# Weight slices issued between the stores of new key rows, another order at the start, and window masks formed once

**Profiler page.** One profiled execution on the slowest core, in us unless ns is written; L12 is line 12 of the kernel. 1 busy time (PEld: TensorE's weight loads), 2 busy tenths in 40 slices (PEclk: granted clock), 3 DMA queues, 4 the chain that ended last, 5 costly groups with the idle time before them and its releaser, 6 DMA issues.

```text
span 449.7 us, 8833 instructions
## 1 busy us (share of the span) xinstructions
PE 397.6 (88%) x3498; PEld 307.9 (68%) x3498; DVE 244.3 (54%) x525; ACT 197.2 (44%) x578; POOL 168.4 (37%) x165
## 2 busy tenths in 40 slices
PE   0599679589898999998999999899999996999994
PEld 0477458356576777776887777678777774778872
DVE  3827297966846656655744455566444453343332
ACT  1243357756626454544544454465354452222121
POOL 5777103876765667665534344352000000000000
PEclk9999689999999999999999999999999998899999
DMA  8269512112211221121311111012000000100001
GB/s 266 63 204 371 223 53 74 34 33 67 62 42 43 68 69 38 43 67 47 91 48 26 37 34 48 23 53 65 2 2 0 1 1 0 48 1 1 0 0 47
DMA packets 16592, 26.93 MB, mean 60 GB/s; under 512 B 5216, under 2 KB 11832, under 8 KB 16552
## 3 DMA queue, kind: packets, MB, share of 16 engines
q0 software_dynamic: 7456, 12.97, 10.2%
q1 hardware_dynamic: 8780, 12.74, 8.3%
q10 hardware_dynamic: 316, 0.67, 0.5%
HBM read 28.59 MB, written 4.22 MB: 73 GB/s over the span
## 4 chain that ended last, share of the span: by engine, by line
PE 69%; DVE 15%; DMA 6%; ACT 5%; issue 4%; POOL 0%; DVEq 0%
PE PS L1336 16%; PE PS L1338 15%; PE PS L1337 15%; PE PS L1157 7%; DMA k_new<-KVN 4%; PE PS L1281 4%; PE PS L1329 3%; DVE PEXP L979 3%; PE PS L1320 2%; PE PS L1322 2%; PE PS L1272 2%; PE PS L1189 1%; DMA WSEL<-in_layers,SIDX 1%; DVE PR L980 1%; PE PS L1214 1%
## 5 line engine op out<-in xcount | busy, mean ns | idle before, releaser
L417 POOL DMA_INDIRECT KV<-k_new,NIDX x64 | 71.2, 1112 | 77.4 <-DMA k_new<-KVN 27.4
L409 POOL DMA_INDIRECT KV<-in_kvpool,OIDX x64 | 64.2, 1003 | 47.7 <-PE PS L1322 29.8
L1336 PE MATMUL PS<-XH,WH 128*128 128x512 f32 x144 | 60.2, 418 | 1.3 <-DVE GA L1017 0.7
L1337 PE MATMUL PS<-XR,WH 128*128 128x512 f32 x144 | 57.5, 399 | 0.0
L1017 DVE SCALAR_TENSOR_TENSOR GA<-TH,PS 128x512 f32<-128x512 f32 x32 | 22.0, 688 | 65.0 <-ACT TH L578 65.0
L1338 PE MATMUL PS<-XH,WR 128*128 128x512 f32 x144 | 57.3, 398 | 0.0
L542 ACT ACTIVATE PEXP<-PS,NMX 128x160 f32<-128x160 f32 x128 | 48.5, 401 | 16.8 <-DVE NMX L968 16.8
L578 ACT ACTIVATE TH<-PS 128x512 f32<-128x512 f32 x32 | 19.1, 597 | 61.8 <-PE PS L1338 61.8
L584 ACT ACTIVATE HH<-HF 128x512 fp32r<-128x512 f32 x32 | 20.2, 632 | 57.9 <-DVE HF L1024 57.9
L1336 PE MATMUL PS<-HH,WH 128*128 128x512 f32 x96 | 40.0, 416 | 3.7 <-DVE HR L1030 3.5
L1338 PE MATMUL PS<-HH,WR 128*128 128x512 f32 x96 | 38.6, 402 | 0.0
(11 more groups left out here) (197 smaller groups left out, 787.1 us busy)
## 6 DMA issues: line engine op xcount, KB each, us to landing
WRAW<-in_wmlp SPq DMA_DIRECT2D x6, 576.0 KB, 11.6
X<-in_x SPq DMA_DIRECT2D x4, 512.0 KB, 6.7
k_new<-KVN SPq DMA_DIRECT2D x8, 256.0 KB, 2.1
out<-QT SPq DMA_DIRECT2D x8, 256.0 KB, 2.4
KV<-k_new,NIDX POOLq DMA_INDIRECT x80, 2.6
KV<-in_kvpool,OIDX POOLq DMA_INDIRECT x64, 2.8
WRAW<-in_wmlp SPq DMA_DIRECT2D x1, 832.0 KB, 4.5
WRAW<-in_wmlp SPq DMA_DIRECT2D x1, 704.0 KB, 17.0
```

What stands on the lines that cost most here:

```text
L409: g.indirect_dma_start(KV0[k % SQ][:, j, :], None, kvpool, bass.IndirectOffsetOnAxis(OIDX[:, QB * k + j:QB * k + j + 1], 0)).then_inc(s_ol ...
L417: g.indirect_dma_start(KV0[k % SQ][:, j, :], None, knew, bass.IndirectOffsetOnAxis(NIDX[:, QB * k + j:QB * k + j + 1], 0), bounds_check=NT ...
L1336: mm(o, wh, high, start=start, stop=False)
L1337: mm(o, wh, rest, start=False, stop=False)
```

**Timings so far.**

| | us |
|---|---|
| median of 3 runs (450.16 to 452.94) | 452.68 |
| the profiled execution, its own time | 451.52 |
| span of the profiled execution | 449.7 |
| PE busy | 397.6 (88%) |
| DVE busy | 244.3 (54%) |
| ACT busy | 197.2 (44%) |
| POOL busy | 168.4 (37%) |

**Reference program.**

```
x: (64, 32, 256); subjects: (64,) picks one of 8 weights
x = x + einsum('bct,bcd->bdt', x, W0[subj]) + b0[subj][:, :, None]
x = x + einsum('bct,bcd->bdt', x, W1[subj])
# attention: 32 new tokens per sequence, paged key/value pool, window of 128
q, k, v = x Wq, x Wk, x Wv              # 8 query heads, 4 kv heads of 32
q, k = rope(rms(q)), rope(rms(k))       # pos = kv_len + arange(32)
write k, v at their slots of the pool; read back all blocks by the table
allowed = (kpos <= pos) & (kpos > pos - 128)
x = x + softmax(where(allowed, q k^T * SCALE, -inf)) v Wo^T
# gated MLP, 256 -> 1024 -> 256, each product with a low-rank addition by subject
x = x + lora_down(silu(lora_gate(x)) * lora_up(x))
```

**Change tried.** SP issues one slice of the MLP's weights behind each of the eight stores to `k_new`, where all eight slices stood ahead of the stores. The inputs of tiles 4 to 15 and WQKV are issued when the first gathered subject weights have landed. The first two `mix` come ahead of the second `matrices`, with the orders of DVE and ACT to match, and bf16 matmuls on constants (`fill`) are added in the first stage. The masks of all 16 tiles are formed on DVE once, go through DRAM (`seen`), and come back for each tile as four copies, one for each 32 rows of the partitions; PE adds them as six matmuls on 32 rows and 64 columns in place of three on 33 rows and 128 columns. The rotations of queries 2 and 3 and the rest parts of weight slices 0 and 1 move on DVE into the attention of the first four tiles, and the high parts of slices 6 and 7 move to its end on ACT. The diff, cut to its core:

```diff
+FAR = 2.0 ** 100
...
 def mask_constants(bf16):
-    t, r, q = np.arange(T), np.arange(KEYS), np.arange(P)
+    t, r, q = np.arange(P) % T, np.arange(KEYS), np.arange(2 * T)
...
-    window = np.where(allowed, 0.0, NEG).astype(bf16)
-    pick = np.concatenate([(q[None, :] % T == t[:, None]), np.ones((1, P))]).astype(bf16)
+    window = np.concatenate([np.tile(FAR * r, (P, 1)), np.where(allowed, 0.0, NEG)], 1).astype(np.float32)
+    pick = (q[None, :] % T == t[:, None]).astype(bf16)
...
-PICK = sb("PICK", [T + 1, P], BF16)
-MASK = [sb(f"MASK_{i}", [T + 1, QB, KEYS], BF16) for i in range(2)]
+PICK = sb("PICK", [P, 2 * T], BF16)
+MASK = [sb(f"MASK_{i}", [P, QB, KEYS], BF16) for i in range(2)]
...
+SEEN = sb("SEEN", [P, NQ, KEYS], BF16, place=seen_at)
...
         if i == 0:
+            sp.wait_ge(s_wsel[0], 32)
...
-        if i == 3:
-            sp.dma_start(LATER[:].rearrange("p a i w -> p (a i w)"), later).then_inc(s_later, 16)
-    sp.wait_ge(s_kvm, 1)
-    sp.dma_start(valid, KVM[:]).then_inc(s_kvd, 16)
-    sp.wait_ge(s_brow, 16)
-    for i in range(NF):
-        cols = piece(i)
-        sp.dma_start(WRAW[:, cols], wmlp[:, cols]).then_inc(s_raw[i], 16)
-        if i == 1:
-            sp.dma_start(WO[:], wo).then_inc(s_wol, 16)
-            sp.dma_start(PICK[:], pick).then_inc(s_mask, 16)
-            for m in range(2):
-                sp.dma_start(MASK[m][0:T, :, :], window.rearrange("t (o r) -> t o r", o=1).broadcast_to([T, QB, KEYS])).then_inc(s_mask, 16)
-    sp.wait_ge(s_kvd, 16)
-    def valid_row(k):
+    sp.dma_start(LATER[:].rearrange("p a i w -> p (a i w)"), later).then_inc(s_later, 16)
+    sp.dma_start(WO[:], wo).then_inc(s_wol, 16)
+    sp.dma_start(PICK[:], pick).then_inc(s_mask, 16)
+    def mask_rows(k):
         wait(sp, s_sc, k - 1)
-        sp.dma_start(MASK[k % 2][T:T + 1, :, :], valid[QB * k:QB * k + QB, :]).then_inc(s_row[k % 2], 16)
-    valid_row(0)
-    valid_row(1)
+        for g in range(G):
+            sp.dma_start(MASK[k % 2][T * g:T * g + T, :, :], seen[k]).then_inc(s_row[k % 2], 16)
     for p in range(NPAIR):
         sp.wait_ge(s_kn, p + 1)
...
         sp.dma_start(knew[pair_tokens(p), :].rearrange("(t p) c -> p t c", p=P), KVN[p % 3][:]).then_inc(s_kst[p % 3], 16)
+        sp.dma_start(WRAW[:, piece(p)], wmlp[:, piece(p)]).then_inc(s_raw[p], 16)
+    sp.wait_ge(s_seen, 1)
+    for b in range(QB):
+        sp.dma_start(seen[:, :, b, :].rearrange("k t r -> t k r"), SEEN[T * b:T * b + T, :, :]).then_inc(s_kvd, 16)
+    sp.wait_ge(s_kvd, 16 * QB)
+    mask_rows(0)
+    mask_rows(1)
...
-        valid_row(k)
+        mask_rows(k)
...
+    act.dma_start(WINDOWS[:].rearrange("p a r -> p (a r)"), window).then_inc(s_win, 16)
...
     matrices(0)
-    act.wait_ge(s_arg, 1)
-    a.activation(TRG, TRK, ACT.Sin).then_inc(s_trg, 1)
-    matrices(1)
...
     for p in range(NPAIR):
         x_t(2 * p)
         x_t(2 * p + 1)
+        if p < 2:
+            matrices(p + 1)
+        if 0 < p < NPAIR - 2:
+            matrices(p + 2)
         if p == 0:
+            act.wait_ge(s_arg, 1)
+            a.activation(TRG, TRK, ACT.Sin).then_inc(s_trg, 1)
+        if p == 1:
...
-        if p == 1:
+        if p == 2:
...
-        if p + 2 < NPAIR:
-            matrices(p + 2)
...
         if p > 0:
         q_pair(p)
         if p == 2:
...
-        if p % 2:
-            high_piece(NF // 2 + p // 2)
+        if p in (3, 5):
+            high_piece(NF // 2 + p // 4)
...
     exps(3)
...
     last_values(3)
+    high_piece(NF - 2)
     act.wait_ge(s_x3, SQ - 1)
...
+    high_piece(NF - 1)
...
-    second_layers(0)
     dve.wait_ge(s_cjp, 1)
...
     v.tensor_tensor(CJ2[T:2 * T], CJ[T:2 * T], CJ2[T:2 * T].bitcast(F32), ALU.subtract).then_inc(s_cj, 1)
+    second_layers(0)
...
+    second_layers(1)
...
-    second_layers(1)
+    second_layers(2)
...
-    v.tensor_scalar(THR[:], kvi, -1.0, float(WINDOW), ALU.mult, ALU.add)
+    v.tensor_scalar(FIRST[:], ints_at(I_KVT, NQ), -FAR, FAR * WINDOW, ALU.mult, ALU.add)
...
-    v.tensor_scalar(KVM[:], cc(C_IOTA, KEYS, B), THR[0:B, 0:1], NEG, ALU.is_lt, ALU.mult).then_inc(s_kvm, 1)
...
-    second_layers(2)
+    second_layers(3)
...
-    second_layers(3)
+    second_layers(4)
...
-    second_layers(4)
+    second_layers(5)
...
-    second_layers(5)
...
+    second_layers(7)
...
-    second_layers(7)
...
     keys_rotated(2)
...
     rope_tables(TCQ, TSQ, 0, s_tcq)
+    dve.wait_ge(s_win, 16)
+    for k in range(NQ):
+        m = v.scalar_tensor_tensor(SEEN[:, k, :], WINDOWS[:, 0, :], FIRST[:, k:k + 1], WINDOWS[:, 1, :], ALU.subtract, ALU.min)
+    m.then_inc(s_seen, 1)
     def q_sum(p):
...
     rope_q(0)
...
+    q_sum(3)
...
-    q_sum(3)
-    rope_q(2)
-    q_sum(4)
-    rope_q(3)
-    for p in range(5, NPAIR):
+    for p in range(4, NPAIR):
...
-    rest_piece(0)
-    rest_piece(1)
...
     maxima(0)
...
+    rope_q(2)
...
+    rope_q(3)
...
+    rest_piece(0)
...
     add_attention(2)
-    rope_q(5)
+    rest_piece(1)
...
+    rope_q(5)
...
+    consts16 = C[:].bitcast(BF16)
+    def fill(o, n):
+        cols = o.shape[1]
+        for _ in range(n):
+            mm(o, consts16[:, 0:P], consts16[:, 0:cols], start=True, stop=True)
...
         if p == 0:
...
+        wait(pe, s_bd, p - 1)
+        fill(PS[:, MATS[p % 2], 2 * P:4 * P], 24 if p == 0 else 1)
...
-        wait(pe, s_bd, p - 1)
...
                 for b in range(QB):
...
     def mix(n):
+        wait(pe, s_xt, n - 2)
+        o = PS[:, MIX[n % 3], 0:2 * P]
+        if n % 2 == 0:
+            fill(o, 6 if n == 0 else 2)
...
-        wait(pe, s_xt, n - 2)
-        o = PS[:, MIX[n % 3], 0:2 * P]
...
     matrices(0)
-    matrices(1)
     for p in range(NPAIR):
         mix(2 * p)
...
-        if p + 2 < NPAIR:
+        if p < 2:
+            matrices(p + 1)
+        if 0 < p < NPAIR - 2:
...
-        if p == 0:
+        if p == 1:
...
-        else:
+        if p > 0:
...
         if p == 5:
...
     keys_values(NPAIR - 1)
+    fill(PS[:, 0, :], 4)
...
-        pe.wait_ge(s_row[k % 2], 16 * (k // 2 + 1))
+        pe.wait_ge(s_row[k % 2], 16 * G * (k // 2 + 1))
...
-        for gp in (1, 0):
-            mm(ring(k, gp)[:, 0:3 * KEYS], PICK[:], mask[:, 0:3, :].rearrange("t b r -> t (b r)"), start=True, stop=False)
-        wait(pe, s_x3, k - 1 if k in (1, 2, 3) else k)
-        mm(ring(k, 2)[:, 0:2 * KEYS], PICK[:], mask[:, 3, :].unsqueeze(1).broadcast_to([T + 1, 2, KEYS]), start=True, stop=False)
+        def place(g):
+            return slice(HD * g, HD * g + HD), slice(64 * (g % 2), 64 * (g % 2) + 64)
+        def masked(gp):
+            for g in (2 * gp, 2 * gp + 1):
+                rows, half = place(g)
+                mm(PS[half, ring_at(k) + gp, 0:3 * KEYS], PICK[rows, :], mask[rows, 0:3, :].rearrange("t b r -> t (b r)"), start=True, stop=False)
+        def masked_3():
+            for g in (0, 1):
+                rows, half = place(g)
+                mm(PS[half, ring_at(k) + 2, 0:2 * KEYS], PICK[rows, :], mask[rows, 3, :].unsqueeze(1).broadcast_to([T, 2, KEYS]), start=True, stop=False)
...
-                rows, half = slice(HD * g, HD * g + HD), slice(64 * (g % 2), 64 * (g % 2) + 64)
+                rows, half = place(g)
...
+        masked(1)
+        masked(0)
+        wait(pe, s_x3, k - 1 if k in (1, 2, 3) else k)
+        masked_3()
...
-    consts16 = C[:].bitcast(BF16)
-    def fill(n):
-        for _ in range(n):
-            mm(PS[:, 1, :], consts16[:, 0:P], consts16[:, 0:4 * P], start=True, stop=True)
...
-    pe.wait_ge(s_mask, 48)
...
+    pe.wait_ge(s_mask, 16)
```

More of the change, by code:

```diff
@@ L132, in two_pi_parts, with build @@
     return float(c1), float(c2), float(c3)
-def build(nc, x, small, ints, wqkv, wo, wmlp, kvpool, windows, consts, later, window, pick, layers, out, knew, valid, blocks_of):
+def build(nc, x, small, ints, wqkv, wo, wmlp, kvpool, windows, consts, later, window, pick, layers, out, knew, seen, blocks_of):
     ctx = ExitStack()
@@ L215, in build @@
         REM = sb("REM", [P, 1])
-        THR = sb("THR", [P, 1])
-        KVM = sb("KVM", [B, KEYS], BF16)
+        FIRST = sb("FIRST", [P, NQ])
+        WINDOWS = sb("WINDOWS", [P, 2, KEYS])
         TWI = sb("TWI", [P, TWN], I32)
@@ L254, in build @@
         RINV = sb("RINV", [P, 2, 2 * QB])
+        seen_at = at[0]
         PE_ = [sb(f"PEXP_{i}", [P, 2, QB, KEYS]) for i in range(2)]
+        SEEN = sb("SEEN", [P, NQ, KEYS], BF16, place=seen_at)
         PR1 = sb("PR1", [P, 2, QB, T])
@@ L287, in build @@
         s_row = [sem("s_row0"), sem("s_row1")]
+        s_win = sem("s_win")
         s_set, s_idx, s_widx, s_tw, s_arg, s_trg, s_tck, s_tcq = (sem(n) for n in (
@@ L296, in build @@
         s_kst = [sem(f"s_kst{i}") for i in range(3)]
-        s_key, s_keyp, s_oidx, s_twv, s_bw, s_brow, s_fb, s_ownp, s_ownk, s_nidxp, s_nidx, s_kvm, s_kvd = (sem(n) for n in (
-            "s_key", "s_keyp", "s_oidx", "s_twv", "s_bw", "s_brow", "s_fb", "s_ownp", "s_ownk", "s_nidxp", "s_nidx", "s_kvm", "s_kvd"))
```

(42 more changed lines are left out.)

**Effect.** New time over old: 0.9684, so faster.

The changed kernel takes 437.81 us in the median (435.47 to 440.13, 4 runs), the kernel before 452.59 us beside it: a ratio of 0.9684, with a 95% interval from 0.9622 to 0.9747. The profiled execution took 437.34 us with a span of 435.2 us, 14.5 us less than before. Ratios here compare undisturbed executions alone (with the masks put back this leaves out one execution of four, and three of six in the second such kernel), so that of a kernel with scattered times is not quite the quotient of its medians.

The account below looks back on a forecast made before the run. The prediction took the first stage to be bound by its chain of pairs, not by any full engine. Its terms summed as 452.7 - 10 - 2 - 4 + 3 = about 440 us; it predicted 439 us, 430 to 447.

Parts of the forecast that it names:

- The stores: First stage: with a weight slice behind each store of new rows, a store meets at most one slice; 10 us off.
- The start: At the start: mixing the first pair before the second pair's matrices, and gathers landing with less beside them, return about 4 us.
- the fills: First stage: the added fills give back perhaps 2 us of the start's gain over the eight pairs, an estimate.
- The masks in row tiles: Scores: six small mask matmuls no longer than three, 0.33 us wait gone; 4 us over 12 tiles where PE is full.
- The charge of 3 us: DVE: 16 mask operations, some 4 us, and about 3 us of weight work plus rotations in attention; 3 us charged in all.
- The way to the other side: Before the first scores: masks through DRAM arrive late, use up 12 us, about 458 us; slower by over 1%: chance 0.05.

Follow-up runs that it names:

- second such kernel: Changed kernel with the masks put back as before, but every later tile at the changed kernel's address: 445.95 us, ratio 0.9724.
- padded kernel: Changed kernel with 128 unused bytes per partition ahead of the masks, no instruction different: 443.21 us, ratio 0.981.
- second median: Changed kernel itself, unaltered, timed again beside the others: 438.58 us, ratio 0.9657.

**Why the prediction was right, and which of its terms were not.**

The forecast was 439 us in a range of 430 to 447; 437.81 us was measured. The main cause is the order on SyncE's queue: with all weight slices put back ahead of the stores of new rows, and nothing else, the changed kernel took 445.24 us, 7.4 us more, about half of the 14.8 us gained, and TensorE had its wait behind the first store again, 6.0 us.

- **The stores, forecast at 10 us, measured at 7.4 us (8.5 us between the profiled spans).** The mechanism was as forecast: before, the first store landed 15.69 us after its issue because it queued behind the slices, and ScalarE waited 10.13 us for it. The failed step is the size: the wait of an engine was taken for the wait of the path. TensorE still had the matmuls of `owner_rows` and the mix of a tile to do, and waited only 4.48 us; another 2.2 us went at half rate behind that wait (eight matmuls in 3.62 us for 1.89, four in 1.22 us for 0.71). The granted clock was 0.50 from 49.6 to 59.2 us, the lower of its two levels, 1.2 GHz. It fell ahead of the wait, in the mix that followed narrow matmuls of 32 columns: four matmuls took 0.99 us there for 0.71. In the changed kernel the clock is 1.00 from 33 to 66 us, with the same narrow matmuls. But with the start put back, where neither TensorE nor ScalarE waits for a store, the same pair ran at half rate too (eight matmuls in 3.13 us), so it is not shown that the order of the stores brings the half rate. The Trainium skill, "DMA: Bandwidth & Descriptors", section "Queues, rings and completion order", states that the issues of one engine share a ring on each DMA engine, whose descriptors are consumed in ring order. The trace agrees: the first store took 15.69 us to land with all eight slices issued ahead of it and 2.4 us with none.
- **The start, forecast at 4 us less 2 us for the fills, brought nothing that can be measured in the times.** With the start put back the kernel took 438.09 us, at a ratio of 0.9675 where the changed kernel has 0.9684. In the traces the start brings the queries 2.7 us forward, 59.36 for 62.02 us, which is near the 2 us forecast; 1.4 us of it are left at the end, as the MLP of the last group took 69.7 us for 68.6. The forecast left out that the earlier mixes would run into a wait for the next subject weights: 3.2 us, until 15.76 us, where the old start has these weights at 16.32 us. Behind it TensorE ran at half rate with either start. Nor is the gain of the start independent: with the slices ahead of the stores the queries started at 69.2 us even with the new start. The slices wait for the row of blocks, which lands later with that start, so they were issued 5 us later than in the kernel before. With the old start, between the kernel before and the changed one with the start put back, the queries lie only 5.5 us apart (67.50 and 62.02 us).
- **The masks in row tiles, forecast at 4 us, about 3 us by the traces.** In a group of four tiles at full clock the old masks cost 0.94 us with the later buffers at their new addresses and 1.06 us with them 128 bytes higher, as before; over the three woven groups that is an estimate of 2.8 to 3.2 us. The timed ratios, 0.9724 with the old masks and the new addresses for 0.9657, say 3.0 us, though their intervals overlap. One tile shows the reason forecast: the wait of 0.33 us between masks and scores is gone, and four masks of 480 columns pass in 0.23 us where two took 0.42 us. The Trainium skill, "TensorEngine Tiling (Array Packing)", section "Tiling Modes", states that a change of the tiling mode drains TensorE and that different tiles work in parallel. The trace agrees on both, with those numbers.
- **The charge of 3 us for work moved into the attention and for 16 mask operations did not show.** The operations took 4.8 us on VectorE, where 4 us were forecast, but the queries start 8.1 us earlier and the attention of the first four tiles ends 8.0 us earlier, so the queries and the attention together gave back 0.1 us. The moved work was never put back alone, so a gain in the same stretch may hide its cost.
- **The way to the other side, masks that arrive late, did not happen.** The masks of all tiles are sent to DRAM at 67.30 us, those of the first tiles fetched from 73.03 us on, and the first scores, at 80.59 us, waited for no mask. SyncE's queue in the changed kernel:

```profile
67.30 2.31 SPq L377 DMA_DIRECT2D keys_seen<-SEEN  x4
73.03 16.56 SPq L365 DMA_DIRECT2D MASK<-keys_seen  x16
```

- **Not in the forecast: activations 128 bytes lower.** The smaller PICK moved every later tile. With 128 unused bytes put back and no other difference, a woven group took 82.44 us in place of 81.77 us, so 2.0 us over three groups.

The terms thus ran 10, 2, 4 and -3 against 7.4, 0, 3 and 0, with 2 us that no term held; these come to 12.4 of the 14.8 us, and no experiment places the rest. The forecast was right partly by luck, because its errors met: too much for the stores and the start, too much charged for the moved work, and a gain that nobody had put in. The third woven group gained 3.28 us, 1.2 us more than the second. It had a granted clock of 0.98 before and 1.00 after; with the old masks and the old addresses at a clock of 1.00 it took 83.35 us, where it took 84.90 us in the kernel before, so 1.55 us of the gain are the clock of that execution.

One thing stays open. The padded kernel's median is 443.21 us, 4.6 us above the changed kernel's second median of 438.58 us, and its ratio of 0.981 lies wholly above 0.9657; the traces show only 2.0 us of that. The traced execution was its fastest, 439.33 us at a mean granted clock of 0.979. The other three had 0.962 to 0.967, below all ten of the changed kernel (0.971 to 0.978). So the clock was lower in them; whether the place brings that was not tried, and the two medians were timed on different chips.

**What to carry to other kernels.**

Before a wait in the profile is counted as a gain, follow it to the engine that is on the path: here 10.1 us of ScalarE were 4.5 us of TensorE, and the half rate beside them came in another kernel without such a wait. When a granted clock is read, compare it with the time of a matmul that is known at both levels. Look at what shares a queue: small stores that others wait for belong ahead of bulk loads that nobody needs yet. And after any change of buffer sizes, compare the rate of untouched instructions, since a smaller tile moves all that lie behind it.

**What the runs showed of the hardware that was not expected.**

Matmuls of 512 columns on f32r operands took 395 ns (in the trace's terms) with their activations at one offset and 391 ns with the same activations 128 bytes lower, the weights unmoved; in one stretch the starts came 0.233 us apart in place of 0.227 us (six products in 1.40 us and in 1.36 us). Over whole executions the mean of the products on the rest of XH was 394 to 395 ns in five traces with the lower place and 399 ns in three with the other, on two chips and with either kind of masks. What about the address matters was not tried.

The profile's clock column read 1.00 from 11 to 28 us in the kernel before and in the changed one with the old start, though four matmuls of a mix took 1.22 us there, as they do where the column reads 0.50, and not the 0.71 us that they take where it reads 1.00 later on. With 30 bf16 matmuls on constants ahead of it the first pair's mix did take 0.71 us, at 10.77 us; after a wait of 3.22 us the next one took 1.22 us again. Beginning early brought the queries 2.7 us forward, and both kernels ended within the scatter of each other.
